# A fused Mamba block and path-choice FFN on eight cores: more zero products between the first matmuls, and three of the second chunk's steps moved

**Profiler page.** How to read it: one execution, slowest core, us unless ns; L and a number is a source line. 1 busy time by engine, 2 the same in 40 slices (tenths; PEclk the granted TensorE clock), 3 DMA queues, 4 the chain that set the end, 5 groups by cost and what they waited for, 6 DMA issues and landing times. The chain is left out here.

```text
span 179.4 us, 2627 instructions; the slowest of 8 cores (169.0 to 179.4 us)
## 1 busy us (share of the span) xinstructions
PE 140.5 (78%) x784; PEld 84.7 (47%) x784; DVE 132.8 (74%) x236; ACT 125.5 (70%) x289; POOL 132.0 (74%) x110
## 2 busy tenths in 40 slices
PE   6779998798984739978429949598849999897960
PEld 1438766446643415635215645165317357553840
DVE  4546481563765798986799974699998989977673
ACT  3555422419999856899859597965789767967662
POOL 2499941335967998999999999999999696750100
PEclk9999999755799765969975975579975599999997
DMA  5915481002899579503689200125400000000101
GB/s 72 291 38 136 109 204 61 0 11 74 219 228 224 122 220 236 167 7 64 155 227 239 55 0 5 56 75 129 114 0 0 0 4 5 25 5 0 44 2 44
DMA packets 10288, 16.43 MB, mean 92 GB/s; under 512 B 2593, under 2 KB 7458, under 8 KB 10274
## 3 DMA queue, kind: packets, MB, share of 16 engines
q1 hardware_dynamic: 10274, 16.27, 36.3%
HBM read 13.67 MB, written 2.59 MB: 91 GB/s over the span
## 5 line engine op out<-in xcount | busy, mean ns | idle before, releaser
L1339 DVE TENSOR_TENSOR_SCAN st<-dec,st 128x996 f32<-128x996 f32 (+2 forms) x40 | 73.7, 1859 | 13.5 <-ACT dec L978 12.8
L1175 POOL TENSOR_TENSOR yc<-st,bc_rep 128x992 f32<-128x992 f32 (+2 forms) x39 | 69.7, 1796 | 12.3 <-DVE st L1339 12.3
L978 ACT ACTIVATE dec<-dt_rep,head 128x248 f32<-128x248 f32 (+2 forms) x160 | 60.4, 420 | 10.7 <-DVE st L1339 10.6
L1154 POOL TENSOR_TENSOR st<-du_rep,bc_rep 128x992 f32<-128x992 f32 (+2 forms) x18 | 35.5, 1970 | 2.7 <-DMA bc_rep<-bc_rows 2.7
L637 PE MATMUL by_bank<-yc,mid 128*32 128x248 f32 (+2 forms) x320 | 27.2, 425 | 2.9 <-POOL yc L1175 2.4
L528 PE MATMUL bank<-ht,wcx 128*128 128x248 f32 (+1 forms) x64 | 20.4, 479 | 0.5 <-ACT dtv L946 0.5
L1322 DVE TENSOR_TENSOR st<-du_rep,by_bank 128x992 f32<-128x992 f32 (+2 forms) x18 | 17.8, 1009 | 3.8 <-PE by_bank L621 2.3
L528 PEld LDWEIGHTS bank<-ht,wcx 128*128 128x128 f32 x64 | 14.7, 258 | 7.3 <-issue 4.1
L637 PEld LDWEIGHTS by_bank<-yc,mid 128*32 128x32 f32 x320 | 7.7, 120 | 15.6 <-issue 7.7
L664 PE MATMUL bank<-head,x 128*128 128x128 f32 x8 | 2.2, 346 | 10.8 <-DVE x L1371 10.0
L682 PE MATMUL bank<-xm,tail 128*128 128x256 f32 (+3 forms) x18 | 8.3, 582 | 2.9 <-ACT u L911 2.3
(11 more groups left out here) (190 smaller groups left out, 254.7 us busy)
## 6 DMA issues: line engine op xcount, KB each, us to landing
dt_rep<-dt_rows SPq DMA_DIRECT2D x24, 124.0 KB, 3.3
du_rep<-du_rows SPq DMA_DIRECT2D x24, 124.0 KB, 3.5
bc_rep<-bc_rows SPq DMA_DIRECT2D x12, 186.0 KB, 4.2
tail<-in_tail SPq DMA_DIRECT2D x1, 800.0 KB, 5.3
dt_rows<-dtv SPq DMA_DIRECT2D x6, 124.0 KB, 2.9
du_rows<-duv SPq DMA_DIRECT2D x6, 124.0 KB, 1.9
bc_rep<-bc_rows SPq DMA_DIRECT2D x4, 156.0 KB, 3.1
taps_all<-in_convw SPq DMA_DIRECT2D x1, 512.0 KB, 6.3
```

Source lines behind the costliest of these rows:

```text
L978: last = activate(cols[:, j, 1:], times[:, j, :], ACT.Exp, scale=a_cols[:, J * k + j, n:n + 1])
L1154: tt(segments(s)[:, :, 1:], replicas(du_rep, c)[:, :, k, :], bc_of(c)[:, 0, n, :].unsqueeze(1).broadcast_to([P, J, CH[c]]), ALU.mult).then ...
L1175: tt(products_of(s), segments(s)[:, :, 1:], bc_of(c)[:, 1, n, :].unsqueeze(1).broadcast_to([P, J, CH[c]]), ALU.mult).then_inc(cmul_done, 1)
L1339: nc.vector.tensor_tensor_scan(states, dec[s % 2][:, 0:size], states, 0.0, ALU.mult, ALU.add).then_inc(scan_done, 1)
```

**Starting point.**

| | before |
|---|---|
| time, median of 3 runs | 181.38 us |
| the profiled execution's own time | 181.37 us |
| its span, the slowest of 8 cores (core 1) | 179.4 us |
| spans of cores 2, 3, 5, 6, 7 | 172.7, 172.5, 169.0, 175.2, 176.1 us |
| busy on core 1: TensorE, VectorE, ScalarE, GpSimd | 140.5, 132.8, 125.5, 132.0 us |
| L796, all zero products of core 1 | 14 records, 6.7 us |
| scans of VectorE (L1339) | 40, 73.7 us busy, 13.5 us idle before, 12.8 of it for ScalarE's decays |

**Computes.**

```python
h = layernorm(x) * norm_w + norm_b
x_, z = split(h @ in_proj_w.T)                  # 256 channels each
x_ = silu(causal_conv4(x_) + conv_b)            # u
dt, B, C = split(x_ @ x_proj_w.T, [64, 80])     # "dbl": 64 + 16 + 16 columns
dt = softplus(dt @ dt_proj_w.T + dt_proj_b)
# scan over the tokens, for each of 256 channels and 16 states:
#   h = exp(dt * A) * h + (dt * u) * B ;  y = sum_n h * C
out = (y + x_ * D) * silu(z) @ out_proj_w.T + residual
x = layernorm(x + out)
x = layernorm(x + ffn(x))   # mix of 3 tokens, 9 paths of width 32, one chosen by argmax, layernorm
```

**Change tried.** Ten more zero products stand in the gaps of the prologue (before the first transposes 9 for 6; after them 2 for 1; after the first projection of x 5 for 3; after the second transposes 3 for 1; after the first `dbl` 2 for 1; after the first `dt` projection 1 for none). In half step 4 TensorE runs the second chunk's `dbl` projection ahead of the first sum of states, not after it. ScalarE's softplus of the second chunk moves from half step 7 to 6, GpSimd's product dt*u of that chunk (and the queue's stores and loads with it) from 9 to 7, and ScalarE's copy of the third pair of transposed tiles from 6 to 8.

```diff
-SECOND_STEPS = dict(TANH_X=3, TANH_Z=4, PROJ_DBL=4, XD=5, PROJ_DT=5, PARTS=7, PROJ_Z=8, Z_ACT=9, POOL_SOFT=9, PROJ_B=12)
+SECOND_STEPS = dict(TANH_X=3, TANH_Z=4, PROJ_DBL=4, XD=5, PROJ_DT=5, PARTS=6, PROJ_Z=8, Z_ACT=9, POOL_SOFT=7, PROJ_B=12)
...
             pe.wait_ge(warm_ready, 1)
-            keep_busy(6)
+            keep_busy(9)
             pe.wait_ge(ones_ready, 1)
             pe.wait_ge(head_loaded, 16)
             transpose_tokens(0)
-            keep_busy(1)
+            keep_busy(2)
             project_first_x(0)
             project_first_x(1)
+            keep_busy(5)
+            transpose_tokens(1)
             keep_busy(3)
-            transpose_tokens(1)
+            project_dbl(0)
+            keep_busy(2)
+            project_first_dt()
             keep_busy(1)
-            project_dbl(0)
-            keep_busy(1)
-            project_first_dt()
...
             for q in range(2 * STEPS):
                 s, odd = q // 2, q % 2
+                if q == before(1, "PROJ_DBL"):
+                    project_dbl(1)
                 if not odd and 0 <= s - SUM_LAG < UNITS:
                     sum_states(s - SUM_LAG)
...
-                for c in range(1, NC):
+                for c in range(2, NC):
                     if q == before(c, "PROJ_DBL"):
                         project_dbl(c)
...
-                    if 1 < c < len(TR_TILES) and q == before(c, "TR_ACT"):
+                    if 1 < c < len(TR_TILES) and q == before(c, "TR_ACT") + 2 * (c == 2):
                         copy_transposed(c)
```

**Predicted.** The slowest core, delayed by TensorE's early clock, sets the time: core 4's 173.9, less 1.25, plus 0.8 overrun, plus 2.0 between span and time gives 175.4; raised to 175.8 us for a core staying late, range 172.5 to 181.

**Outcome.** Change in run time: -5.1%.

| | before | after |
|---|---|---|
| time, median | 181.54 us (4 runs, 181.35 to 181.99) | 172.06 us (4 runs, 171.62 to 173.34) |
| ratio | | 0.9488, 95% interval 0.9422 to 0.9554 |
| span of the slowest core in the profiled run | 179.4 us | 170.0 us |
| fastest core | 169.0 us | 167.7 us |
| spread of the eight cores | 10.4 us | 2.3 us |

The kernel is 5.1% faster.

What follows compares the result with a forecast made beforehand.

Steps and rivals of the forecast that it cites:

- The slowest core sets the time, and its spread comes from TensorE's clock in the first third: Prologue to second chunk's softplus: core 1 falls 9.5 us behind at the low clock and never makes it up.
- The zero products raise the clock on every core early: First matmuls' gaps: ten extra zero products fill them, so that no core is as late as core 1.
- They overrun their gaps by 0.8 us: Prologue gaps: products about 0.43 us each at low clock, half at high; 0.8 us added to the slowest core's span.
- The slowest core should then resemble core 4 of the profile before, 173.9 us: Whole-kernel span: slowest core becomes like core 4, at the low clock only in parts, 173.9 us before other terms.
- 0.4 us allowed for a core that stays late: Prologue: cores 6 and 7, also low there, show a core may stay late; forecast raised from 175.4 to 175.8 us.
- The earlier dbl, softplus and dt*u give 1.25 us: Second chunk: the moved steps should remove VectorE's 1.25 us wait for du_rep, at most that.
- Slower: Core 1, gapless from 12 to 30 us, stays slow despite more zeros: 181.9 or 183 us; chance 0.11.

**Why the direction was right and the size too small.**

**Main cause.** The kernel went from 181.5 to 172.1 us, where 175.8 was forecast. The gain comes from the zero products in the gaps between 6 and 14 us: with them TensorE is at the 2.4 GHz level on all eight cores before the long groups of the prologue. With the ten products alone the kernel took 173.1 us, beside runs of the kernel before at 181.7. With only the seven that stand behind the first transposes it took 173.5, beside 181.3; with only the three more ahead of them 180.5, no gain beyond the noise. With the moved steps alone it took 179.1, and with none of the prologue's zero products 181.6, both beside 181.7. With both parts all eight cores do the second chunk's x (eight L528 matmuls) in 1.94 us, where three cores, the three slowest, took 3.68 before. The Trainium skill, "TensorE: Matmul & The Clock Gate", section "What's actually happening", says that the default state is throttled and that activity releases the throttle. The run without the prologue's zero products agrees on the default: its first transposes take 0.66 us on every core, against 0.41 at the high level. On the release this case agrees in part only: the slowest core before the change was busy for 18.0 of 18.0 us from 12 to 30 us and did its L528 groups in 3.68 us all the same.

**"The slowest core sets the time, and its spread comes from TensorE's clock in the first third": right.** Before the change core 1, the slowest, was 9.5 us behind core 0 at the second chunk's softplus and 9.2 at the end. After the change the softplus falls between 27.6 and 28.9 us on all cores, and the spans lie within 2.3 us.

**"The zero products raise the clock on every core early": right.** With both parts the first L608 group takes 1.30 us on all eight cores. Before, which cores were early was chance: in seven runs of the kernel before, the slowest was core 5, 2, 0, 0, 3, 7 and 5. In the profiled run cores 0 and 5 had the high level by 15 us, core 1 only at about 30, and it was at the low level again from about 33 to 46.

**"They overrun their gaps by 0.8 us": wrong.** The core is at the high level by then: two products take 0.59 us, three 0.81. On core 5, where TensorE sat idle for ScalarE's u, the first dbl matmuls start 0.15 us after it is ready (12.03 to 12.18). On core 0, behind three zero products, they start 0.15 us after it as well (11.13 to 11.28), and on the worst of the eight cores 0.3 us. Core 0's first dt projection starts at 12.43 us after, 13.83 before.

**"The slowest core should then resemble core 4 of the profile before, 173.9 us": the step that failed.** The forecast of 175.8 us was 3.7 us too high. This term, the span before the moved steps are taken off, is 3.1 us of it: with the ten zero products alone the slowest core ended at 170.8. The overrun (0.8 us allowed, almost none seen) and 0.4 us allowed for a core that stays late make most of the rest; the moved steps, priced at 1.25 us for 0.8 measured, go the other way. Core 4 was taken as the worst that stays when no core is as late as core 1. But core 4 was itself at the low level up to about 9 us, from 12.6 to about 16 and from 26 to 33. Its second chunk's dbl (L585, the projection that yields dt, B and C) and its softplus (L946) before the change:

```profile
26.30 1.92 PE L585 MATMUL bank<-u,mid 128*96 128x248 f32 x4
...
35.31 0.65 ACT L946 ACTIVATE dtv<-bank 128x248 f32<-128x248 f32 x2
```

and those of core 5:

```profile
24.87 1.08 PE L585 MATMUL bank<-u,mid 128*96 128x248 f32 x4
...
30.99 0.65 ACT L946 ACTIVATE dtv<-bank 128x248 f32<-128x248 f32 x2
```

Core 4 ended 4.9 us later than core 5, at 173.9 against 169.0. The fastest cores of that profile, 169.0 and 170.2, would have been the nearer measure: with the 2.0 us between span and time they give 171.0 to 172.2, and 172.06 was measured. That this comes out so exactly is in part chance, as the cores still differ by 2.3 us after the change.

**"The earlier dbl, softplus and dt*u give 1.25 us": not borne out at the high level.** With the products in both kernels the difference is 0.8 us (172.3 against 173.1), inside the spread of the runs. The traces of core 0 show a reason why it is little. With the products alone (start us, us, engine line op, [idle before <-releaser]):

```profile
29.00 1.10 PE L574 MATMUL bank<-ht,head 128*128 128x248 f32 x4 [0.25 <-ACT ht L900]
...
30.86 0.65 ACT L947 ACTIVATE dtv<-bank 128x248 f32<-128x248 f32 x2
...
40.02 2.28 DVE L1323 TENSOR_TENSOR st<-du_rep,by_bank 128x992 f32<-128x992 f32 x2 [1.21 <-DMA du_rep<-du_rows]
```

Core 0 with both parts:

```profile
27.95 0.65 ACT L949 ACTIVATE dtv<-bank 128x248 f32<-128x248 f32 x2
...
31.79 1.83 PE L574 MATMUL bank<-ht,head 128*128 128x248 f32 x4 [3.98 <-ACT ht L902]
...
33.41 2.84 PE L528 MATMUL bank<-ht,wcx 128*128 128x248 f32 x8
...
36.72 0.32 DVE L1351 SCALAR_TENSOR_TENSOR zs<-by_bank,zs 128x156 f32<-128x156 f32 x1 [2.83 <-PE by_bank L637]
...
40.40 2.29 DVE L1325 TENSOR_TENSOR st<-du_rep,by_bank 128x992 f32<-128x992 f32 x2 [0.63 <-DMA du_rep<-du_rows]
```

The softplus is 2.9 us earlier (27.95 for 30.86), and VectorE's wait for du_rep falls from 1.21 to 0.63 us, but VectorE reaches the second chunk's first product no sooner (40.40 for 40.02). The 2.9 us went to another wait. ScalarE's copy of the transposed tiles stands two half steps later; the z projection writes to the PSUM bank that this copy empties, so TensorE idles 3.98 us for it, and its clock falls. The same core in stretches of 4 us (stretch, its length, busy us of TensorE, its weight loads, VectorE, ScalarE and GpSimd, then granted clock, DMA share, GB/s), with both parts:

```profile
28.00:32.00 4.00, 0.21 (x1) 0.21 (x2) 3.25 (x3) 3.97 (x10) 3.59 (x5) 1.00 0.49 170
32.00:36.00 4.00, 4.00 (x12) 3.18 (x11) 1.65 (x2) 2.67 (x9) 4.00 (x4) 0.57 0.80 156
```

and with the products alone:

```profile
28.00:32.00 4.00, 2.30 (x16) 1.36 (x17) 2.92 (x3) 3.57 (x7) 2.25 (x4) 1.00 0.03 10
32.00:36.00 4.00, 3.79 (x25) 2.62 (x23) 1.69 (x3) 3.99 (x11) 4.00 (x5) 1.00 0.70 221
```

TensorE is busy for 0.21 of 4 us, the clock then averages 0.57, and the third chunk's x takes 2.84 us for 1.94. VectorE waits 2.83 us for the sum of states behind it. That this hand-back would go away with the copy put back was not tried.

The moved steps also had an effect on the clock that the forecast did not have. Without them, over the five kernels with the old order, 16 of 40 cores were at the low level in the second chunk's dbl or dt projection, at 24 to 38 us (L602 2.02 us for 1.10), the slowest core of the products-alone run among them; with them none of 24 was (three profiled runs). In the old order TensorE idles 1.66 us for VectorE just ahead of the first sum and the dbl comes behind it; in the new order the dbl stands in that gap. Against that, with the moved steps all 24 cores did the first half of the third chunk's x, behind the new 4 us gap, in 2.48 to 3.51 us for 1.94. The moves thus shift the low stretch more than they remove it. Where the prologue runs at the low level the same moves may be worth more: 179.1 us alone, against 181.7, which the spread of the kernel before (178.1 to 182.1) does not settle.

**"Slower", with a chance of 0.11.** The ground was that core 1 had no gap from 12 to 30 us and was still slow, so that more zeros might not raise its clock. The observation is sound, but it did not carry over to the gaps ahead of 12 us, where bf16 zero products were added and all eight cores rose. Whether it is their type or shape that counts, or only that the gaps are filled, was not tried.

**What to carry to other kernels.**

When one program runs on several cores with like data, compare the cores of one profile first. If they differ by several per cent, time the same matmul group on each; the fastest core of the profile, not a middling one, is then the nearer estimate of the kernel with the clock high everywhere. Try zero products in the gaps of the early stage and not only at its start: here a longer first group alone raised the clock by 7 us, and all cores had lost it by 14 us. Judge them by the duration of a group that follows, not by the mean granted clock, and watch what a reordering does to TensorE's idle time, for here a 4 us gap was followed by a low stretch that took back what the moved steps had won.

**What the runs showed of the hardware.**

- A core stayed at the 1.2 GHz level while its records showed it busy without a gap: before the change core 1 was busy for 6.00 of 6.00 us in 18 to 24 us and again in 24 to 30, with L528 groups of 3.68 us. With seven more bf16 zero products of 128x512 between the float32 groups up to about 15 us, all eight cores had the high level before the L608 group at 13.6 to 15.1 us (1.30 us each).
- The recorded granted clock was not to be trusted early in the kernel: on core 1 before the change it averaged 1.00 from 12 to 30 us, while the matmuls took nearly twice the time they take at 2.4 GHz (L528 3.68 us for 1.94). The durations decide.
- A level once reached was lost within the prologue: with nine products at the start, and the later ones as before, all eight cores did L557 in 0.78 us at about 7 us, and all of them did L608 at the low level (2.37 to 2.42 us) at about 14 us.
- Without the prologue's zero products seven of the eight cores did the first L528 group in 3.60 or 3.68 us, and one in 1.94.
